# Graph attention with a running segment maximum: small copies of the carry chain moved between engines

**Trace summary.** How to read it: one execution, slowest core, us unless ns; L and a number is a source line. 1 busy time by engine, 2 the same in 40 slices (tenths; PEclk the granted TensorE clock), 3 DMA queues, 4 the chain that set the end, 5 groups by cost and what they waited for, 6 DMA issues and landing times. The chain is left out here.

```text
span 1515.5 us, 24125 instructions
## 1 busy us (share of the span) xinstructions
PE 1249.5 (82%) x6835; PEld 964.2 (64%) x6835; DVE 1077.7 (71%) x2556; ACT 811.4 (54%) x2534; POOL 932.0 (62%) x883
## 2 busy tenths in 40 slices
PE   6888767667766767667676789999999999999998
PEld 2434444444444444445444478889898899999897
DVE  5746767877777778787778779876766666666665
ACT  1255656756666667666766644555543344444442
POOL 2346556666666666666665556766765477667764
PEclk9999888988888989998989999999999999999999
DMA  5367756666666666666665020101000000000002
GB/s 197 119 209 211 229 169 189 198 177 198 190 185 181 200 184 204 181 195 190 203 180 175 25 80 29 53 25 36 13 15 22 1 21 15 14 15 15 1 11 75
DMA packets 74401, 175.40 MB, mean 116 GB/s; under 512 B 11517, under 2 KB 37082, under 8 KB 74274
## 3 DMA queue, kind: packets, MB, share of 16 engines
q0 software_dynamic: 37632, 124.28, 28.6%
q1 hardware_dynamic: 34970, 48.25, 9.5%
q10 hardware_dynamic: 1672, 1.33, 0.3%
HBM read 159.91 MB, written 13.91 MB: 115 GB/s over the span
## 5 line engine op out<-in xcount | busy, mean ns | idle before, releaser
L679 POOL DMA_INDIRECT ring<-kv_rows,idx x464 | 467.7, 1008 | 287.9 <-issue 117.2
L753 ACT ACTIVATE ring<-ring 128x64 f32<-128x64 f32 x1800 | 442.4, 336 | 17.8 <-issue 16.6
L1274 POOL TENSOR_TENSOR wm<-k_gf,wm 128x512 fp32r<-128x512 f32 (+1 forms) x224 | 264.7, 1184 | 146.4 <-DVE wm L1773 146.4
L1373 ACT ACTIVATE k_gf<-psF,k_scT 128x512 f32<-128x512 f32 (+1 forms) x224 | 164.2, 734 | 258.2 <-PE psF L1544 247.1
L1773 DVE CAST wm<-k_gf 128x512 fp32r<-128x512 f32 (+1 forms) x224 | 169.8, 762 | 158.1 <-ACT k_gf L1373 156.5
L799 PE MATMUL psA<-ring,oh 128*128 128x260 f32 x912 | 272.1, 427 | 10.8 <-DVE k_acc L1005 10.6
L773 PE MATMUL psQ<-k_q,ohT 128*128 x1392 | 221.1, 300 | 62.6 <-issue 60.9
L971 DVE TENSOR_TENSOR prod<-psQ,ring 128x512 f32<-128x512 f32 x232 | 157.5, 679 | 89.7 <-remote 35.6
L773 PEld LDWEIGHTS psQ<-k_q,ohT 128*128 128x128 bf16 x1392 | 129.1, 103 | 120.2 <-issue 91.1
L799 PEld LDWEIGHTS psA<-ring,oh 128*128 128x128 f32 x912 | 176.1, 215 | 38.3 <-issue 11.1
L1011 DVE TENSOR_REDUCE alpha<-prod 128x8 f32<-128x512 f32 x232 | 155.6, 671 | 0.2
(11 more groups left out here) (283 smaller groups left out, 2631.6 us busy)
## 6 DMA issues: line engine op xcount, KB each, us to landing
ohT<-step_destinations SPq DMA_DIRECT2D x29, 512.0 KB
ring<-kv_rows,idx POOLq DMA_INDIRECT x464
kv_rows<-kvst SPq DMA_DIRECT2D x25, 260.0 KB, 2.1
we<-in_L_ffn_W SPq DMA_DIRECT2D x16, 256.0 KB, 2.7
residual<-qst SPq DMA_DIRECT2D x25, 128.0 KB
xs<-in_x SPq DMA_DIRECT2D x2, 1024.0 KB, 7.9
resin<-residual SPq DMA_DIRECT2D x4, 512.0 KB
we<-in_L_ffn_Wo SPq DMA_DIRECT2D x8, 256.0 KB, 2.7
```

The costliest lines, as they stand in the source:

```text
L679: nc.gpsimd.indirect_dma_start(out=ring[:, LT * (j % CP) + k, j // CP:j // CP + 2, :].rearrange("p t e -> p (t e)"), out_offset=None, in_= ...
L753: last = nc.scalar.activation(row[:, 0:D], row[:, 0:D], ACT.Copy, scale=row[:, D:HW_])
L1274: nc.gpsimd.tensor_tensor(low[:, i % 2, m, 0:w], gf[:, n % 4, 0:w], high[:, i % 2, m, 0:w], ALU.subtract).then_inc(s_gl, 1)
L1373: nc.scalar.activation(gf[:, n % 4, 0:cols(g)], ps, ACT.Relu, bias=bias, scale=scale).then_inc(s_ev, 1)
```

**Starting point.**

| what | us |
|---|---|
| time, median of 3 (lowest, highest) | 1518.2 (1510.64, 1518.57) |
| the profiled execution's own time / its span | 1517.28 / 1515.5 |
| TensorE busy, share of the span | 1249.5, 82% |
| VectorE | 1077.7, 71% |
| GpSimd | 932.0, 62% |
| ScalarE | 811.4, 54% |

**Reference program.**

```python
qi, kj, vj = q[dst], k[src], v[src]
alpha = jnp.sum(qi * kj, axis=-1) / jnp.sqrt(jnp.float32(D))
m = jax.ops.segment_max(alpha, dst, num_segments=n)
ex = jnp.exp(alpha - m[dst])
denom = jax.ops.segment_sum(ex, dst, num_segments=n)
a = ex / (denom[dst] + 1e-16)
out = jax.ops.segment_sum(a[..., None] * vj, dst, num_segments=n)
```

**Patch.**

- ScalarE, not VectorE, copies the forward carries `inh`. It does so at the head of its step 3.
- The scans take their initial value straight from PSUM (`psR`), without the copies `cin` and `bin_`.
- The first column of `tails` is written by a TensorE product of the last chunk's carry with a 1, just before the product that writes the other columns. VectorE's copy goes.
- The minimum min(fd, 0) becomes Relu(-fd) on ScalarE, and its exponential takes the scale with the other sign.
- The rescale factor is spread over all partitions by a row of ones, made once, in place of a one-hot made per chunk; `noh` is then joined by a maximum in place of an addition.

```diff
-    nc.scalar.activation(fx[:, :], fm[:, :], ACT.Exp, scale=SCALE).then_inc(s_fx, 1)
+    # ScalarE, step 3, before the row scalings
+    if staged(i, j, fresh) and jj == 3:
+        act.wait_ge(s_mv, NV * m + V_CARRY)
+        nc.scalar.activation(inh[:, :, :], carry[:, :, 0:W], ACT.Copy).then_inc(s_inh, 1)
...
+    # ScalarE, step 6
+        act.wait_ge(s_mv, NV * m + V_FD)
+        nc.scalar.activation(fm[:, :], fd[:, :], ACT.Relu, scale=-1.0).then_inc(s_drop, 1)
+        act.wait_ge(s_drop, m + 1)
+        nc.scalar.activation(fx[:, :], fm[:, :], ACT.Exp, scale=-SCALE).then_inc(s_fx, 1)
...
     # TensorE
                 if jj == 1:
                     pe.wait_ge(s_mv, NV * m + V_F1)
+                    if m:
+                        nc.tensor.matmul(tails[:, :, 0], one[0:1, 0:1], carry[:, :, W], start=True, stop=True)
...
                 if jj == 2:
-                    pe.wait_ge(s_mv, NV * m + V_INH)
+                    pe.wait_ge(s_inh, m + 1)
...
-                    nc.tensor.matmul(psM[0:BP, 400:400 + H], oh0[:, :], fx[:, :], start=True, stop=True).then_inc(s_mp, 1)
+                    nc.tensor.matmul(psM[0:BP, 400:400 + H], orow[:, :], fx[:, :], start=True, stop=True).then_inc(s_mp, 1)
...
     # VectorE
-                if at == (2, 2):
-                    seen(V_CARRY)
-                    nc.vector.tensor_copy(inh[:, :, :], carry[:, :, 0:W]).then_inc(s_mv, 1)
-                if at == (3, 0):
+                if at == (3, 1):
                     dve.wait_ge(s_mp, mp + T_CARRY)
-                    nc.vector.tensor_copy(cin[:, :], psR[0:R, 128:129]).then_inc(s_mv, 1)
-                if at == (3, 1):
-                    seen(V_CIN)
-                    nc.vector.tensor_tensor_scan(out=F2[:, :], ..., initial=cin[:, 0:1],
+                    nc.vector.tensor_tensor_scan(out=F2[:, :], ..., initial=psR[0:R, 128:129],
...
-                if at == (5, 0):
-                    seen(V_FD)
-                    nc.vector.tensor_scalar(fm[:, :], fd[:, :], 0.0, None, ALU.min).then_inc(s_mv, 1)
-                    nc.vector.tensor_scalar(oh0[:, :], iotaF[0:1, 0:BP], dstR[0:1, bass.ds(W * m, 1)], None,
-                                            ALU.is_equal).then_inc(s_mv, 1)
+                if at == (5, 1):
                     dve.wait_ge(s_mp, mp + T_IV)
-                    nc.vector.tensor_copy(tails[:, :, 0], carry[:, :, W]).then_inc(s_mv, 1)
-                    nc.vector.tensor_copy(bin_[:, :], psR[0:R, 384:385]).then_inc(s_mv, 1)
-                if at == (5, 1):
-                    seen(V_BIN)
-                    nc.vector.tensor_tensor_scan(out=Gm[:, ::-1], ..., initial=bin_[:, 0:1], ...
+                    nc.vector.tensor_tensor_scan(out=Gm[:, ::-1], ..., initial=psR[0:R, 384:385], ...
...
-                    nc.vector.tensor_scalar(fac, psM[0:BP, 400:400 + H], noh[:, at_noh:at_noh + 1], None, ALU.add)
+                    nc.vector.tensor_scalar(fac, psM[0:BP, 400:400 + H], noh[:, at_noh:at_noh + 1], None, ALU.max)
```

More of the change, by code:

```diff
@@ L514, in _ @@
                     backward(t - AT_ENDS - 1)
-(V_ALPHA, V_F1, V_CARRY, V_INH, V_CIN, V_F2, V_B1, V_BACK, V_IV, V_FD, V_FMIN, V_OH0, V_NEXT, V_BIN, V_G,
- V_DIFF, V_FAC) = range(1, 18)
-NV = 17
+(V_ALPHA, V_F1, V_CARRY, V_F2, V_B1, V_BACK, V_IV, V_FD, V_G, V_DIFF, V_FAC) = range(1, 12)
+NV = 11
 (T_IN, T_TAIL, T_CARRY, T_HEAD, T_IV, T_OUT, T_FAC) = range(1, 8)
@@ L549, in attend @@
         oh = sb("oh", [P, NO, LT, BP])
-        oh0 = sb("oh0", [1, BP])
+        orow = sb("orow", [1, BP])
         prod = sb("prod", [P, 2, LT * HID])
@@ L559, in attend @@
         Gm = sb("Gm", [R, P])
-        cin = sb("cin", [R, 1])
-        bin_ = sb("bin_", [R, 1])
         carry = sb("carry", [1, H, W + 1])
@@ L587, in attend @@
         s_nrow, s_exp, s_fx, s_resc = sem("s_nrow"), sem("s_exp"), sem("s_fx"), sem("s_rescaled")
+        s_drop, s_inh = sem("s_drop"), sem("s_inh")
         s_pvd = sem("s_pv_dve")
@@ L729, in at @@
                     places(CR * i + j // CP + 1, (j // CP + 1) % 2, fresh and j < CP)
+                m = CR * i + j // CP - 1
+                jj = j % CP
+                if staged(i, j, fresh) and jj == 3:
+                    act.wait_ge(s_mv, NV * m + V_CARRY)
+                    nc.scalar.activation(inh[:, :, :], carry[:, :, 0:W], ACT.Copy).then_inc(s_inh, 1)
                 if fresh and QEARLY + j < NB:
                     project_out(QEARLY + j)
-                m = CR * i + j // CP - 1
-                jj = j % CP
                 if staged(i, j, fresh):
@@ L739, in at @@
                     if jj == 6:
-                        act.wait_ge(s_mv, NV * m + V_FMIN)
-                        nc.scalar.activation(fx[:, :], fm[:, :], ACT.Exp, scale=SCALE).then_inc(s_fx, 1)
+                        act.wait_ge(s_mv, NV * m + V_FD)
+                        nc.scalar.activation(fm[:, :], fd[:, :], ACT.Relu, scale=-1.0).then_inc(s_drop, 1)
+                        act.wait_ge(s_drop, m + 1)
+                        nc.scalar.activation(fx[:, :], fm[:, :], ACT.Exp, scale=-SCALE).then_inc(s_fx, 1)
                         act.wait_ge(s_mv, NV * m + V_DIFF)
@@ L858, in _ @@
             nc.vector.memset(heads, NEG).then_inc(s_set, 1)
+            nc.vector.memset(orow[:, :], 1.0)
             dve.wait_ge(s_set, 3)
@@ L910, in maximum @@
                                                  initial=NEG, op0=ALU.add, op1=ALU.max).then_inc(s_mv, 1)
-                if at == (2, 2):
-                    seen(V_CARRY)
-                    nc.vector.tensor_copy(inh[:, :, :], carry[:, :, 0:W]).then_inc(s_mv, 1)
-                if at == (3, 0):
+                if at == (3, 1):
                     dve.wait_ge(s_mp, mp + T_CARRY)
-                    nc.vector.tensor_copy(cin[:, :], psR[0:R, 128:129]).then_inc(s_mv, 1)
-                if at == (3, 1):
-                    seen(V_CIN)
-                    nc.vector.tensor_tensor_scan(out=F2[:, :], data0=nrow[:, 0:P], data1=psM[0:R, 0:P], initial=cin[:, 0:1],
+                    nc.vector.tensor_tensor_scan(out=F2[:, :], data0=nrow[:, 0:P], data1=psM[0:R, 0:P], initial=psR[0:R, 128:129],
                                                  op0=ALU.add, op1=ALU.max).then_inc(s_mv, 1)
@@ L935, in maximum @@
                     nc.vector.tensor_tensor(fd[:, :], tails[:, :, 0], back[:, :, 0], ALU.subtract).then_inc(s_mv, 1)
-                if at == (5, 0):
-                    seen(V_FD)
-                    nc.vector.tensor_scalar(fm[:, :], fd[:, :], 0.0, None, ALU.min).then_inc(s_mv, 1)
-                    nc.vector.tensor_scalar(oh0[:, :], iotaF[0:1, 0:BP], dstR[0:1, bass.ds(W * m, 1)], None,
-                                            ALU.is_equal).then_inc(s_mv, 1)
+                if at == (5, 1):
                     dve.wait_ge(s_mp, mp + T_IV)
-                    nc.vector.tensor_copy(tails[:, :, 0], carry[:, :, W]).then_inc(s_mv, 1)
-                    nc.vector.tensor_copy(bin_[:, :], psR[0:R, 384:385]).then_inc(s_mv, 1)
-                if at == (5, 1):
-                    seen(V_BIN)
                     nc.vector.tensor_tensor_scan(out=Gm[:, ::-1], data0=psM[0:R, P + 1:2 * P + 1][:, ::-1], data1=F2[:, ::-1],
-                                                 initial=bin_[:, 0:1], op0=ALU.add, op1=ALU.max).then_inc(s_mv, 1)
+                                                 initial=psR[0:R, 384:385], op0=ALU.add, op1=ALU.max).then_inc(s_mv, 1)
                 if at == (6, 0):
@@ L955, in maximum @@
                     nc.vector.tensor_scalar(fac[:, :], psM[0:BP, 400:400 + H], noh[:, at_noh:at_noh + 1], None,
-                                            ALU.add).then_inc(s_mv, 1)
+                                            ALU.max).then_inc(s_mv, 1)
             def at(i, j, fresh):
```

**After the run.** New time over old: 1.0237, so slower.

| | us |
|---|---|
| before, median of 10 (lowest, highest) | 1518.4 (1510.6, 1519.9) |
| after, median of 10 (lowest, highest) | 1552.8 (1548.0, 1558.8) |
| ratio after to before | 1.0237, 95% interval 1.0213 to 1.0262 |
| the profiled execution of after: time / span | 1549.53 / 1547.7 |

The account below looks back on a forecast made before the run. The prediction took VectorE to bound the attention loop: 0.57 us less per chunk over 29 chunks gives 16.5 us at most, of which about 8 to 9 us stay, giving 1509 us, range 1497 to 1522 us.

Parts of the forecast that it names:

- The step that put the carries' copy 0.8 us behind the carry scan: Attention loop, ScalarE: copy ends 0.8 us after the scan, TensorE's carry product starts some 0.7 us later, mostly absorbed by slack.
- The step that what leaves VectorE shortens the loop: Attention loop: VectorE, busiest at 548.4 of 710 us, loses six small instructions per chunk, saving 16.5 us at most.
- The sum itself, 0.57 us per chunk: VectorE, per chunk: 0.39 us for minimum, one-hot and two copies, 0.10 for the carries' copy, 0.08 for the carry column.
- halved the gain for the stalls: Attention loop: stalls and the later carry product take half of the gain, so about 8 to 9 us stay.
- the products and activations added are cheap: Two small activations and one small product per chunk: ScalarE and TensorE have room on average; Relu goes where ScalarE waited anyhow.
- the strongest way to the other side: TensorE queues for ScalarE's copy every chunk, delaying expansion and VectorE: 10 us slower, 1528 us; slower by over 0.5% had 0.15.
- a delay of 0.7 us: In the 1528 us case, the next expansion comes 0.7 us later per chunk, plus 0.2 us for two added instructions.
- TensorE would stand for ScalarE's copy: In the 1528 us case, TensorE stands in its queue for ScalarE's copy of the carries in every chunk.

**Why the prediction was wrong.**

The prediction was 1509 us (1497 to 1522) with faster as the likeliest outcome; measured were 1552.8 us, 2.4 per cent slower than before (1.0213 to 1.0262).

**The main cause is ScalarE's instruction order, above all the place of a copy that the diff doesn't touch.** ScalarE writes the gather indices `idx`, for which GpSimd waits once per chunk, behind `nrow` (its copy of a TensorE transpose) and eight row scalings. In the changed kernel `nrow` waits about 5 us in most chunks, the indices come 2.1 us behind it, and GpSimd stood for them 74.5 us between 250 and 800 us; in the kernel before it was 18.9 us. With the index copy put ahead of `nrow` the changed kernel took 1507.2 us (ratio 0.9992), and the kernel before with the same edit 1496.6 us (0.9890). So the change costs 2.4 per cent with the indices late and 1.0 with them early. With the carries' copy `inh` back on VectorE it is 1.4 per cent with the indices late (1535.7 us) and nothing with them early (1497.6 us, 0.9886, against 0.9890). The larger part of the loss, 1.4 of 2.4 per cent, hangs on the late indices. A difference between two of these ratios is known to 0.5 to 0.7 points, so this is the larger part by the figures, and not beyond doubt.

The smaller part, 1.0 per cent, is the copy of the forward carries on ScalarE. It cost 0.9 per cent when made alone in the kernel before (1529.0 us), and 1.1 with the indices early. With the indices late it gave back 1.0 when taken back alone; but the TensorE product that fills a column of `tails` gave back 0.8 when that alone was taken back (1539.5 us, ratio 1.0159), and both together 0.9 (1531.8 us). In the changed kernel itself the two cannot be told apart by these runs.

**The step that put the carries' copy 0.8 us behind the carry scan, so that slack would mostly absorb it, failed: it was read from one chunk.** The copy begins 2.7 us behind the scan. TensorE stood 34.4 us for it between 250 and 800 us, where it stood 5.8 us for VectorE's copy, and VectorE stood 28.6 us for the product behind it, where it stood 12.6. What counts is the time from `nrow` to the carry scan, as the 24 row scalings and the index copy between `nrow` and the carries' copy take 6.0 us (508.78 to 514.78). In the chunk that was read, the scan began 5.0 us after `nrow` (500.60 to 505.64), near the longest of that kernel. In six of its 29 chunks it began 2.9 us after it, as in this one of the kernel before:

```profile
425.56 0.27 ACT L738 ACTIVATE nrow<-psM 64x128 f32<-64x128 f32 x1 [4.82 <-remote]
...
427.65 0.20 ACT L716 ACTIVATE idx<-k_srcI 128x16 int32<-128x16 int32 x1
...
428.12 1.23 POOL L679 DMA_INDIRECT ring<-kv_rows,idx  x1 [3.77 <-ACT idx L716]
...
428.45 0.28 DVE L907 TENSOR_TENSOR_SCAN carry<-k_fwd,psR 1x68 f32<-1x68 bf16 x1
```

There all that the changed kernel shows is at hand: a long wait before `nrow`, GpSimd standing 3.8 us for the indices, and the scan close behind `nrow`. In the kernel after, 22 of 29 chunks are like this (2.9 to 3.1 us). With the copy one step earlier in ScalarE's order, behind 16 scalings, VectorE's wait fell to 1.1 us and the kernel took 1535.1 us, the same as with the copy on VectorE: the place costs, not the engine.

**The step that what leaves VectorE shortens the loop, by 16.5 us at most with half of it staying, failed: nothing stayed.** The sum itself, 0.57 us per chunk, holds. VectorE was the busiest engine, but 161.6 of its 710 us were idle. The prediction halved the gain for the stalls without working out what ends them, and they were not only "remote" and "issue": 25.8 us before the step's multiplication are put down to TensorE's product `psQ`. Without the two copies `cin` and `bin_`, and with nothing added anywhere, the kernel took 1532.2 us (ratio 1.0123, interval 1.0038 to 1.0208). With the indices early and the carries' copy on VectorE, VectorE was busy 14.8 us less in a stretch of 710 us than in the kernel before with early indices, and the time was the same.

**That the products and activations added are cheap is not settled.** The `tails` product taken back alone gave 0.8 per cent, and nothing on top of the carries' copy taken back. The Relu on ScalarE and the row of ones were not taken back alone; in the kernel of 1497.6 us, which has all three, they cost nothing that shows.

**That the strongest way to the other side named 1528 us, and the move of the carries' copy alone took 1529.0 us, is chance.** The 1528 us were for the whole change, with 0.57 us per chunk saved and a delay of 0.7 us. For the move alone its terms give about 0.7 us over 29 chunks, 20 us, and 14 were measured; the copy began 2.5 us after the scan's end in the median chunk of that kernel. That TensorE would stand for ScalarE's copy was right. What it lacked was the index copy, and with it the larger part of the loss.

**What stays open** is why the change brings `nrow` late in 22 chunks and not in 7, and how a late gather holds VectorE up. The transpose that `nrow` waits for ends at 532.32 us by its row, and `nrow` starts at 535.61. The Trainium skill, in Perfetto Trace Analysis, section Tensor Engine Instruction (MATMUL, LD_WEIGHTS), says that the end of a matmul in the profile is estimated from its size and that its semaphore goes out only once PSUM has acknowledged the writes. The trace agrees in so far as the signal comes after the row's end, here 3.3 us after it.

In this chunk VectorE's waits before two multiplications (one put down to `psQ`, one remote) end at 523.11 and 535.56, 1.1 and 1.3 us after GpSimd's last gather instruction of an unbroken row ended (521.97 and 534.24). So it is with all 22 late starts of `nrow` in the changed kernel: they came 0.9 to 1.5 us after the end of a gather, and none while gathers followed one another. It looks as if GpSimd's issuing held the signals back, or as if GpSimd itself had to wait for them. But a signal can come as late without a row's end: with the indices early and the carries' copy on VectorE, three late starts of `nrow` fell inside such a row, one of them 3.1 us after the transpose's end:

```profile
730.12 0.27 PE L806 MATMUL psM<-k_ident,stc 128*64 128x128 f32 x1
...
732.10 0.95 POOL L677 DMA_INDIRECT ring<-kv_rows,idx  x1 [0.30 <-issue]
...
733.35 0.95 POOL L677 DMA_INDIRECT ring<-kv_rows,idx  x1 [0.30 <-issue]
733.45 0.27 ACT L736 ACTIVATE nrow<-psM 64x128 f32<-64x128 f32 x1 [3.90 <-remote]
...
734.61 0.94 POOL L677 DMA_INDIRECT ring<-kv_rows,idx  x1 [0.30 <-issue]
```

In that kernel `nrow` still waited 91.6 us in 19 waits, and the kernel was fast, so the late signal costs mainly through what stands behind it. How the wait for `idx` gets into the time is argued, from GpSimd's round in the changed kernel: from 511.33 to 538.16 us it takes 26.8 us, as long as the chunk, and apart from 3.9 us for `idx` and 1.9 us for VectorE it issues gathers, with gaps of 0.3 to 0.6 us between them.

TensorE's clock is a rival that no run separates. Its mean over the stretch of 710 us was 0.84 to 0.87 in every kernel that was slower than the one before (0.89), and 0.88 to 0.89 in the three with early indices. Whether the lower clock makes a part of the loss, or only follows from it, is not shown.

**What to carry to other kernels.**

Before an instruction moves to another engine, read its new place in that engine's order over several chunks, counting all that stands between it and the last wait there; the chunk read here was near the best of 29. In a loop of engines in lockstep, look also for work that stands behind a wait it doesn't need, such as an index copy that feeds a far engine: here it turned small shifts elsewhere into a loss, and moving it ahead of the wait was worth more than all six removed instructions. A busiest engine that idles as much as VectorE here, 23 per cent of the stretch, is a warning that the removal of its work need not shorten anything.

**What the runs showed of the hardware that was not expected.**

With two VectorE copies of 0.14 and 0.15 us per chunk removed and nothing added, a kernel measured 1.2 per cent slower (0.4 to 2.1). ScalarE's copy that waits for nothing but a transpose began up to 5.3 us after the end that the trace gives for the transpose in the changed kernel, and up to 5.0 us after it in the kernel before, where it began within 0.1 us of it in 16 of 29 chunks. In the changed kernel the wait before `nrow` repeats almost exactly from chunk to chunk (5.01 and 4.98 us in two neighbouring ones), where the kernel before had, between 250 and 800 us, 16 waits of mean 2.9 us that the trace could put down to TensorE and three of 4.8 us that it couldn't. The mean granted clock over the 710 us was 0.89 before, 0.85 after, and 0.89 again with early indices and the copy on VectorE; the clock was not varied alone, so what part of the time it makes is open.
